# A two-layer graph attention kernel: Wk on another queue, and the program order of every engine laid out in half-tile beats

**Profile.** One profiled execution on the slowest core, in us unless ns is written; L12 is line 12 of the kernel. 1 busy time (PEld: TensorE's weight loads), 2 busy tenths in 40 slices (PEclk: granted clock), 3 DMA queues, 4 the chain that ended last, 5 costly groups with the idle time before them and its releaser, 6 DMA issues. The chain is left out here.

```text
span 160.0 us, 2940 instructions; the slowest of 8 cores (155.3 to 160.0 us)
## 1 busy us (share of the span) xinstructions
PE 135.6 (85%) x956; PEld 84.5 (53%) x956; DVE 102.0 (64%) x331; ACT 97.3 (61%) x238; POOL 44.6 (28%) x57
## 2 busy tenths in 40 slices
PE   7636796999998999969999698899799799889940
PEld 7401143864573665447577365366547567437830
DVE  0000255687347768397757896969969545799983
ACT  0320063769979596765749859998939940236840
POOL 3202710325441502653250391500400010210232
PEclk9995579999999999999999999999999999999997
DMA  4979991000000000000000000000000000000212
GB/s 90 248 179 198 335 301 67 4 0 4 0 4 0 0 0 4 0 0 0 6 0 0 0 4 0 2 0 4 2 2 0 0 4 0 0 33 0 68 66 98
DMA packets 6074, 6.90 MB, mean 43 GB/s; under 512 B 1035, under 2 KB 4524, under 8 KB 6060
## 3 DMA queue, kind: packets, MB, share of 16 engines
q1 hardware_dynamic: 5040, 6.03, 12.5%
q10 hardware_dynamic: 1020, 0.69, 2.4%
HBM read 5.67 MB, written 1.05 MB: 42 GB/s over the span
## 5 line engine op out<-in xcount | busy, mean ns | idle before, releaser
L596 ACT ACTIVATE probs<-probs,shift 128x512 f32<-128x512 f32 x64 | 46.3, 728 | 12.4 <-DVE shift L737 12.1
L737 DVE CUSTOM_DVE_ANT_0 probs<-score_bank,mask_a 128x512 f32<-128x512 f32 x64 | 42.6, 682 | 10.7 <-issue 7.0
L607 ACT COPY pT<-ring 128x512 f32<-128x512 f32 x48 | 28.1, 585 | 18.4 <-PE ring L446 18.2
L446 PEld LDWEIGHTS ring<-ident,probs 128*128 128x128 f32 x256 | 28.2, 140 | 16.2 <-issue 13.2
L446 PE MATMUL ring<-ident,probs 128*128 128x128 f32 x256 | 35.9, 279 | 0.7 <-ACT pT L607 0.5
L434 PE MATMUL score_bank<-k_f,q_f 32*128 32x512 f32 x128 | 19.2, 670 | 5.2 <-DVE shift L737 4.2
L323 POOL COPY rden_wide<-rden 128x128 f32<-128x128 f32 x16 | 4.9, 304 | 48.2 <-DVE rden L755 48.1
L467 PE MATMUL o_bank<-pT,v 128*32 128x256 f32 x256 | 16.9, 385 | 0.0
L748 DVE COPY pT<-ring 128x512 f32<-128x512 f32 x16 | 11.0, 687 | 7.5 <-PE ring L446 7.5
L543 PE MATMUL ring<-rows,g_pT 128*128 128x256 f32 x64 | 15.3, 385 | 0.5 <-DVE pT L748 0.4
L338 POOL TENSOR_SCALAR mask_g<-adj_in 128x512 bf16<-128x512 int32 x8 | 15.5, 1934 | 0.7
(11 more groups left out here) (92 smaller groups left out, 174.7 us busy)
## 6 DMA issues: line engine op xcount, KB each, us to landing
adj_in<-in_adj SPq DMA_DIRECT2D x8, 256.0 KB, 8.6
xT_in<-in_xT SPq DMA_DIRECT2D x4, 256.0 KB, 10.1
rows<-in_x SPq DMA_DIRECT2D x2, 512.0 KB, 11.3
out_x<-g_p SPq DMA_DIRECT2D x4, 128.0 KB, 1.7
out_x<-adj_in SPq DMA_DIRECT2D x4, 128.0 KB, 1.7
wq<-in_Wq ACTq DMA_DIRECT2D x1, 256.0 KB, 6.3
wv<-in_Wv SPq DMA_DIRECT2D x1, 256.0 KB, 8.5
wk<-in_Wk ACTq DMA_DIRECT2D x1, 256.0 KB, 10.9
```

Of the source, the lines that this page charges most:

```text
L446: mm = pe.transpose(bank[:, t * P:(t + 1) * P], probs[n % PROB_BUFS][:, t * P:(t + 1) * P], ident[:])
L596: act.activation(masked, masked, ACT.Exp, scale=-1.0, bias=shift[:, n:n + 1], accum_out=den[:, u, j:j + 1]).then_inc(exp_done, 1)
L607: act.copy(pT[w % 2][:, j, :, half * P:(half + 1) * P], bank_of("turn", 0, n)[:].rearrange("p (t q) -> p t q", t=NT)).then_inc(act_took, 1)
L737: dve.tensor_tensor_reduce(probs[n % PROB_BUFS][:], score_bank[j][:], mask_a[b][:, t, :], -SCALE, BIG, ALU.add, ALU.min, shift[:, n:n + 1] ...
```

**Starting point.**

| what | value |
|---|---|
| time, median of 3 | 162.48 us (161.99 to 162.74) |
| the profiled execution | 162.04 us, span of its slowest core 160.0 us |
| spans of cores 0 to 7 | 157.6, 157.0, 158.7, 159.0, 157.1, 160.0, 159.6, 155.3 us |
| TensorE busy on the slowest core | 135.6 us (85% of the span) |
| VectorE, ScalarE, GpSimd busy | 102.0, 97.3, 44.6 us |
| TensorE busy from 0 to 26 us | 17.32 us of 26 |
| TensorE busy from 30 to 60 us | 28.90 us of 30 |
| granted TensorE clock, 12 to 20 us | 0.50 (1.2 GHz); 1.00 (2.4 GHz) before 10 us and after 22 us |

**Reference program.**

```python
# layer 0: 8 heads of 32
q, k, v = x @ Wq + bq, x @ Wk + bk, x @ Wv + bv
attn = softmax(where(adj > 0, q @ k.T / sqrt(32), -1e9))        # per head
x = layernorm(x + relu((attn @ v) @ Wo + bo))
# layer 1: graph attention
h = x @ W.T
e = leaky_relu(h @ a1 + (h @ a2).T, 0.2)
x = layernorm(x + elu(softmax(where(adj == 0, -1e9, e)) @ x))
```

**Patch.** Wk is asked for on SyncE's queue, directly behind xT, and bv and bo follow on the same queue. A round is split into two beats, and each operation of each engine has its own lag in beats. ScalarE and VectorE take projections at beats of their own, later than those at which TensorE writes them. V's second projection, the spread scales, the widening, the inversion of the sums, the second half of `weigh` and the stages of the second layer get beats of their own. `take_turned` is split as before, every fourth tile to VectorE.

```diff
-KEEP_WARM = {0: 8, 8: 16, 11: 4}
+KEEP_WARM = {0: 8, 16: 16, 22: 4}
+BEATS = 2
+TURN, TAKE_ACT, TAKE_DVE = (8, 7, 8)
+INVERT, WIDEN, SPREAD, TAKE_SCALES = (9, 11, 15, 15)
+SCORES, WEIGH, WEIGH_REST, NORMALISE = (0, 17, 18, 20)
+PROJECT_OUT, RESIDUAL, STATISTICS, DEVIATION, POWER, NORMAL, COLUMNS = (20, 22, 23, 26, 26, 31, 34)
+FIRST_QK, FIRST_QK_TAKEN = ((3, 6), (3, 4))
+FIRST_V, FIRST_V_TAKEN = ((6, 11), (6, 14))
+NEXT_QK, QK_TAKEN = ((28, 36, 48, 56), (30, 38, 48, 58))
+NEXT_V, V_TAKEN = ((64, 70), (66, 74))
+FOLD, FOLD_TAKEN, LOW_BO = (33, 33, 37)
+GRAPH, TAKE_F2 = ((94, 150), (94, 150))
+SCORE = ((8, 14, 24, 32), (10, 15, 20, 24))
+EXP = ((10, 17, 26, 36), (10, 16, 22, 28))
+TURN_GRAPH = ((16, 25, 37, 38), (16, 22, 27, 34))
+SUM = ((24, 32, 40, 56), (23, 28, 34, 40))
+ELU = ((24, 32, 40, 54), (22, 28, 34, 41))
+ADD = (126, 134, 158, 176, 184, 190, 198, 202)
-        TURN, INVERT, SPREAD, WEIGH, PROJECT_OUT = 4, 5, 7, 8, 10
-        GRAPH = (47, 75)
-        SCORE = ((0, 4, 8, 12), (1, 3, 6, 9))
-        EXP = ((5, 9, 13, 17), (5, 8, 11, 14))
-        SUM = ((12, 16, 20, 27), (11, 14, 17, 20))
-        FINISH = (63, 67, 79, 88, 92, 95, 98, 101)
-        FIRST_QK, FIRST_V = {2: 1, 3: 2}, {0: 4, 1: 6}
-        NEXT_QK, NEXT_V, FOLD = (14, 18, 24, 28), (32, 36), 16
...
 SyncE:
-            sp.dma_start(xT_in[0][:, 0, :], xT[0, 0:P, :]).then_inc(d_xT[0][0], 16)
-            sp.dma_start(xT_in[0][:, 1, :], xT[0, P:2 * P, :]).then_inc(d_xT[0][1], 16)
+            for c in range(FT):
+                sp.dma_start(xT_in[0][:, c, :], xT[0, c * P:(c + 1) * P, :]).then_inc(d_xT[0][c], 16)
+            sp.dma_start(wk[:], Wk.rearrange(by_feature, p=P)).then_inc(d_wk, 16)
             sp.dma_start(adj_in[0][:, 0, :], adj[0, 0:P, :]).then_inc(d_adj[0][0], 16)
             sp.dma_start(wv[:], Wv.rearrange(by_feature, p=P)).then_inc(d_wv, 16)
+            sp.dma_start(bv_all[:], ...).then_inc(d_bv, 16)
...
             sp.dma_start(wo[:], Wo.rearrange(by_feature, p=P)).then_inc(d_wo, 16)
+            sp.dma_start(bo_all[:], ...).then_inc(d_bo, 16)
...
 ScalarE:
             act.dma_start(bias_in[:, 1, :], bk).then_inc(d_bias, 16)
-            act.dma_start(wk[:], Wk.rearrange("(c p) n -> p c n", p=P)).then_inc(d_wk, 16)
-            act.dma_start(bv_all[:], ...).then_inc(d_bv, 16)
-            act.dma_start(bo_all[:], ...).then_inc(d_bo, 16)
...
 TensorE, in the loop over beats n:
-                scores(unit_at(n))
+                scores(unit_at(n - SCORES))
                 weigh(pair_at(n - WEIGH), 0)
-                weigh(pair_at(n - WEIGH - 1), 1)
-                turn(n - TURN)
+                weigh(pair_at(n - WEIGH_REST), 1)
+                turn(tile_at(n - TURN))
...
 ScalarE:
-                weights(n)
+                weights(tile_at(n))
...
-                take_scales(pair_at(n - SPREAD))
-                take_turned(n - TURN + 1)
+                take_scales(pair_at(n - TAKE_SCALES))
+                take_turned(tile_at(n - TAKE_ACT))
...
 VectorE:
-                take_turned(n - TURN)
+                take_turned(tile_at(n - TAKE_DVE))
                 invert(unit_at(n - INVERT))
-                normalise(pair_at(n - WEIGH - 2))
-                residual(row_at(n - PROJECT_OUT - 1))
+                normalise(pair_at(n - NORMALISE))
+                residual(row_at(n - RESIDUAL))
```

More of the change, by code:

```diff
@@ L24 @@
 PROB_BUFS = 8
-DVE_TAKES = 4
+DVE_TILES = (3, 7)
 DVE_MASKS = 2
 WARM_UPS = 12
-KEEP_WARM = {0: 8, 8: 16, 11: 4}
+KEEP_WARM = {0: 8, 16: 16, 22: 4}
[4 more added lines that the diff above has]
+PROJECT_OUT, RESIDUAL, STATISTICS, DEVIATION, POWER, NORMAL, COLUMNS = (20, 22, 23, 26, 26, 31, 34)
+ROW_APART = 4
+FIRST_QK, FIRST_QK_TAKEN = ((3, 6), (3, 4))
[6 more added lines that the diff above has]
+EXP = ((10, 17, 26, 36), (10, 16, 22, 28))
+RECIP = ((17, 26, 34, 42), (19, 24, 29, 37))
+TURN_GRAPH = ((16, 25, 37, 38), (16, 22, 27, 34))
+TAKE_GRAPH = ((16, 25, 36, 40), (16, 22, 28, 34))
+SUM = ((24, 32, 40, 56), (23, 28, 34, 40))
+ELU = ((24, 32, 40, 54), (22, 28, 34, 41))
+ADD = (126, 134, 158, 176, 184, 190, 198, 202)
+SPREAD2 = (134, 158, 176, 184, 190, 196, 202, 204)
+POWER2 = (136, 160, 174, 184, 192, 196, 202, 204)
+NORMAL2 = (157, 176, 185, 191, 197, 201, 205, 207)
 def build_program(nc, x, xT, adj, Wq, bq, Wk, bk, Wv, bv, Wo, bo, W1, a1, a2, out):
@@ L46, in build_program @@
     SCALE = float(HD) ** -0.5
-    ROUNDS = TILES + PER_B + 10
+    ROUNDS = BEATS * (TILES + PER_B + 12)
+    ROW_FIRST = BEATS * (PAIR + HG)
     IS_Q = (True, False, False, True)
@@ L145, in build_program, with tile_at, unit_at @@
         held = sem("held")
[L148 to L152, removed]
+        def tile_at(m):
+            n, rest = divmod(m, BEATS)
+            return n if 0 <= n < TILES and not rest else None
+        def unit_at(m):
+            n = tile_at(m)
+            return n // HG if n is not None and n % HG == 0 else None
         def unit(u):
@@ L157, in unit, with pair_at, row_at, graph_at @@
             return 2 * pair + k % 2, k // 2
-        def pair_at(n):
-            u = unit_at(n)
+        def pair_at(m):
+            u = unit_at(m)
             return u // 2 if u is not None and u % 2 else None
[L164 to L171, removed]
+        def row_at(m):
+            pair, k = divmod(m - ROW_FIRST, BEATS * 2 * PAIR)
+            return 2 * pair + k // ROW_APART if 0 <= pair < ROWS // 2 and k in (0, ROW_APART) else None
+        def graph_at(m):
+            return [(b, m - first) for b, first in enumerate(GRAPH) if m >= first]
+        def place_of(m, beats):
+            return beats.index(m) if m in beats else None
         def by_dve(n):
-            return n % DVE_TAKES == DVE_TAKES - 1
+            return n % PAIR in DVE_TILES
         def taken(n):
-            dve = (n + 1) // DVE_TAKES
+            dve = sum(by_dve(k) for k in range(n + 1))
             return dve, n + 1 - dve
@@ L185, in took @@
             return (dve_took, dve) if by_dve(n) else (act_took, act)
-        ROW_FIRST, ROW_APART = PAIR + HG, 2
-        TURN, INVERT, SPREAD, WEIGH, PROJECT_OUT = 4, 5, 7, 8, 10
-        COLUMNS = 7
-        GRAPH = (47, 75)
-        SCORE = ((0, 4, 8, 12), (1, 3, 6, 9))
-        EXP = ((5, 9, 13, 17), (5, 8, 11, 14))
-        TURN_GRAPH = ((8, 12, 18, 20), (8, 11, 14, 17))
-        SUM = ((12, 16, 20, 27), (11, 14, 17, 20))
-        ELU = ((12, 16, 20, 28), (12, 15, 18, 21))
-        FINISH = (63, 67, 79, 88, 92, 95, 98, 101)
-        FIRST_QK, FIRST_V = {2: 1, 3: 2}, {0: 4, 1: 6}
-        NEXT_QK, NEXT_V, FOLD = (14, 18, 24, 28), (32, 36), 16
         def at_stage(b, k, stage):
@@ L212, in ring_order @@
             for n in range(ROUNDS):
-                if tile(n - TURN):
-                    yield "turn", 0, n - TURN
+                if tile_at(n - TURN) is not None:
+                    yield "turn", 0, tile_at(n - TURN)
                 if pair_at(n - SPREAD) is not None:
@@ L219, in ring_order @@
                     yield "wo", 0, r
[L220 to L225, removed]
+                if n in FIRST_QK:
+                    yield "qk", 0, 2 + FIRST_QK.index(n)
+                if n in FIRST_V:
+                    yield "v", 0, FIRST_V.index(n)
                 if n in NEXT_QK:
@@ L246, in bank_of @@
             return ring[ring_place[use] % RING_BANKS]
-        def finish_at(n, behind):
-            r = FINISH.index(n) - behind if n in FINISH else -1
-            return r if r >= 0 else None
         def freed(name, b, i):
@@ L281, in _ @@
             by_feature = "(c p) n -> p c n"
-            sp.dma_start(xT_in[0][:, 0, :], xT[0, 0:P, :]).then_inc(d_xT[0][0], 16)
-            sp.dma_start(xT_in[0][:, 1, :], xT[0, P:2 * P, :]).then_inc(d_xT[0][1], 16)
+            for c in range(FT):
+                sp.dma_start(xT_in[0][:, c, :], xT[0, c * P:(c + 1) * P, :]).then_inc(d_xT[0][c], 16)
+            sp.dma_start(wk[:], Wk.rearrange(by_feature, p=P)).then_inc(d_wk, 16)
             sp.dma_start(adj_in[0][:, 0, :], adj[0, 0:P, :]).then_inc(d_adj[0][0], 16)
             sp.dma_start(wv[:], Wv.rearrange(by_feature, p=P)).then_inc(d_wv, 16)
+            sp.dma_start(bv_all[:], bv.rearrange("(a d) -> a d", a=1).to_broadcast([P, D])).then_inc(d_bv, 16)
             for t in range(1, NT):
@@ L290, in _ @@
             sp.dma_start(wo[:], Wo.rearrange(by_feature, p=P)).then_inc(d_wo, 16)
+            sp.dma_start(bo_all[:], bo.rearrange("(a d) -> a d", a=1).to_broadcast([HD + 1, D])).then_inc(d_bo, 16)
             sp.dma_start(rows[0][:], x[0].rearrange("(t p) d -> p t d", p=P)).then_inc(d_rows[0], 16)
@@ L358, in _ @@
             for n in range(ROUNDS):
[L359 to L364, removed]
+                widen(unit_at(n - WIDEN))
+                power1(row_at(n - POWER))
+                power2(place_of(n, POWER2))
+                layer, t = divmod((n // BEATS - 8) // HG, NT)
+                if n % (BEATS * HG) == 0 and layer == 0:
                     mask_attention(1, t)
```

(74 more changed lines are left out.)

**Estimate beforehand.** TensorE was taken to bound the kernel from about 26 to 140 us, with waits for data before that. 162.5 less 4.7 (start), 1.3 (beats) and 0 (tail) gave 156.5 us, range 153.5 to 160.0 us.

**Effect.** Faster: a run takes 9.3% less time than it did.

The changed kernel takes 147.86 us (median of 4, 146.08 to 148.89), against 162.61 us before (161.99 to 163.29); the ratio is 0.907, with a 95% interval of 0.896 to 0.918. The profiled execution has spans of 141.2 to 144.0 us, the slowest on core 7. These are lines of its page: busy time, and in 40 slices TensorE's busy tenths and its granted clock.

A forecast was written before the change was run, and what follows sets the result against it.

The forecast's parts named there:

- the start: Ahead of the steady work: Wk requested third on SyncE's queue lands sooner, giving 4.7 us on the slowest core.
- the beats: Steady work: they keep the work and nearly its order; about half of 2.5 us of waits goes, 1.3 us.
- the tail: Chain of graph softmax, sums and normalisation at the end: keeps nearly its rounds, so 0 us.
- every core would use Wk near 10 us: First projection by Wk: every core like core 7 or a little better, against 13.23 us on the slowest core before.
- the smaller figure: Start: core 7's span only 4.7 us shorter than core 5's, though its second scores came 6.4 us ahead; 4.7 taken.
- Late adjacency tiles: Start: adjacency tiles come one transfer later, but the first maximum did not wait for the first mask; at most 1 us.
- 4.2 us for maxima ahead of scores: TensorE, about 26 to 140 us: five waits for VectorE's maxima, forecast to stay whole.
- 2.5 us at the scales' transposes: TensorE's waits for ScalarE's copies and GpSimd's widening; with transposes later and widening earlier, about half, 1.3 us, goes.
- scores and turns keep their order: Steady work: reason given for the 4.2 us of waits ahead of scores staying.
- waits little: TensorE between about 26 and 140 us: bounds the kernel, with waits of 4.2 us and 2.5 us named.
- The way to slower: Reordered beats hold ring banks longer, 0.4 us in each of sixteen units, start gains nothing: 164 us; slower's chance 0.04.

**Why the prediction missed: the start was sized about right, the steady part was taken for full.**

The forecast was 156.5 us with a range of 153.5 to 160.0 us; the kernel takes 147.86 us. The direction was right. (The steady part below is the stretch from the third group of scores to the first transposes of the second batch's graph probabilities.) The sum was 162.5 less 4.7 us for the start, less 1.3 us for the beats, less nothing for the tail.

**The main cause** is the new order of instructions, not the queue. In the steady part it gave 7.75 us (111.31 to 103.56 us on nearly every core), and V's early projection ahead of it another 1.8 us. With the beats alone, and the old requests, the kernel took 153.03 us against 163.12 us: 10.1 us where 1.3 us had been forecast. The rest is the earlier start by the queue: with it alone the kernel took 157.07 us, 6.05 us less.

**The queue and the start: the mechanism was right, and the size about right.** The forecast was that every core would use Wk near 10 us, at full clock. With the queue alone they did at 8.1 to 10.4 us, and the sixteen matmuls took 1.9 to 2.0 us in place of up to 3.65 us. The forecast was 4.7 us; the 6.05 us measured has an interval of 4.4 to 7.3 us. The granted clock of the slowest core before was 0.50, the level of 1.2 GHz, from 12 to 20 us; it fell inside a wait of 3.78 us for Wk. In the changed kernel it stays at 1.00, the level of 2.4 GHz, up to 26 us on the slowest core, and Wk's matmuls took 1.93 to 1.96 us on all eight. On TensorE's clock, the Trainium skill says, in "TensorE: Matmul & The Clock Gate", section "What's actually happening", that a gate between the clock's source and the array passes pulses by how busy the engine has been; by that rule, the trace agrees.

**The start's price was cut for a reason that wasn't there.** Core 7 of the kernel before had started 6.4 us ahead of core 5, but ended only 4.7 us ahead, and the forecast took the smaller figure without saying where the difference had gone. Core 7 lost it to a fall of its clock at 108 us, which no other core had there: eight matmuls of a graph sum took 3.68 us there, and 1.99 us on core 5. Its steady part is 112.97 us for that reason alone, beside 111.3 us on the other seven; and with the queue alone no core gave anything back (111.28 to 111.35 us on all eight). Late adjacency tiles, for which the forecast allowed up to 1 us, cost 0.48 us ahead of the second scores on that run's slowest core, and 0.2 us in the steady part of one core of the changed kernel; whether their later request or a slow transfer made them late is not shown.

**"The beats keep the work and nearly its order", so 1.3 us: this step failed.** It priced the change by the list of TensorE's waits, 4.2 us for maxima ahead of scores and 2.5 us at the scales' transposes, and let the first stay "for scores and turns keep their order" and half of the second go. Measured, the 4.2 us went altogether (1.45 us of them ahead of the second scores) and of the 2.5 us 1.8 us stayed. Scores and turns do keep their order; but what makes the maxima late is VectorE's order. In the kernel before, VectorE stood 2.16 us at the copy of a projection that TensorE had yet to write, with maxima behind it, and TensorE then waited 1.47 us for the last of them. The Trainium skill, in "Perfetto Trace Analysis", section "Tensor Engine Instruction (MATMUL, LD_WEIGHTS)", calls VectorE, ScalarE and GpSimd strictly first-in first-out; by that rule, the trace agrees. With that copy and two others put back in the beat of their projection, and V's second projection in its old place, VectorE stood 2.94 and 1.49 us at two of them and the steady part took 2.74 us more. Each row of this table is the changed kernel with one thing put back:

| put back | steady, us | more, us |
|---|---|---|
| nothing | 103.56 | |
| takes of the second batch's projections, and V's second projection | 106.30 | 2.74 |
| places of the scales (inverting, widening, transposing) | 105.70 | 2.14 |
| first half of weighing (the product with V) ahead of a turn (a tile's transposes) instead of behind it | 105.52 | 1.96 |
| scales and weighing together | 107.65 | 4.09 |

Added up these are 2.74 + 4.09 = 6.83 of the 7.75 us, but they do not fall where the kernel before lost its time. From scores to scores, the kernel before took 0.43 us more than the changed one between the fifth and sixth, where the takes put back cost 1.01 us, and 0.54 us more between the ninth and eleventh, where the put-backs cost 1.45 us; 0.9 us of this is the scales', and in the kernel before, with V's second projection in its old place, TensorE did not wait at them there. On the other hand 0.59 us between the eleventh and twelfth scores, 1.20 of 2.17 us between the fifteenth and sixteenth (a graph sum with its transposes), and the fall from 5.56 to 4.74 us between the transposes of the second batch's columns and its first graph transposes came back with nothing that was put back. So about 5.1 us lie where the measured steps act, and about 2.6 us with the other lags (layer norms, second layer, the fold). None of those was put back by itself, so which of them did it stays open.

**TensorE was taken for full.** The forecast said that it "waits little" from 26 to 140 us. In the steady part it was idle for 9.72 us of 111.29, and is now idle for 4.67 us; 2.7 us more came out of what counts as busy. A part of that is weighing joined in one piece: split by a turn, it and the turn take 2.59 us, joined 2.45 us. The Trainium skill says, in "TensorEngine Tiling (Array Packing)", section "Key Properties", that a change of tiling mode makes the engine drain first; weighing writes tiles of 128x32 and turns of 128x128, and the split has two such changes more. The 0.14 us fits that, but no run here separates the drain from another cost of the switch.

**One projection of V ahead of the second scores: not priced at all.** On every core the stretch from second to third scores went from 6.68 to 4.70 us. The time ahead of the second scores had been idle, 1.45 us of it in a wait. From the first matmul by Wk to the second scores now takes 9.35 us on most cores, against 9.14 us with the queue alone, so the net gain is 1.8 us.

**The tail at nothing: right.** 16.04 us before and 15.82 us after, on the slowest cores.

**The way to slower did not happen, and its sum does not add up.** It priced 0.4 us in each of sixteen units and a start that gains nothing at 164 us; 162.5 + 6.4 is 168.9 us. No new wait for a ring bank appeared.

**What to carry to other kernels.**

Where several engines share a loop with fixed lags, look in each helper engine for instructions that stand waiting for an input while others that could run lie behind them; their cost turns up later and elsewhere, as the main engine's wait for something else. Place a copy out of PSUM behind the instructions that can run already, and a small operation with a slow producer behind a long one that needs nothing. And measure such changes between two marks inside the trace: that stretch repeated within 0.1 us from core to core wherever the clock held and no tile landed late (a late one added 0.2 to 0.4 us, and 1.5 us once), while whole times varied by 2 us with the first transfers.

**What the runs showed of the hardware.**

TensorE's clock can fall to its lower level behind a short lull in the middle of a full stretch, on one core and not on another with the same lull. The windows of core 7 of the kernel before, and its timeline at that place (columns of the windows: us, busy us of PE, PEld, DVE, ACT and POOL, granted clock, DMA share, GB/s):

```profile
106.00:108.00 2.00, 1.26 (x9) 0.62 (x6) 2.00 (x7) 2.00 (x7) 0.70 (x2) 1.00 0.00 0
108.00:110.00 2.00, 1.59 (x5) 1.28 (x5) 1.78 (x5) 1.23 (x4) 0.98 (x1) 0.62 0.01 4
110.00:112.00 2.00, 2.00 (x6) 1.25 (x4) 0.22 (x2) 0.00 (x0) 0.00 (x0) 0.52 0.00 0
```

```profile
108.46 3.68 PE L543 MATMUL ring<-rows,g_pT 128*128 128x256 f32 x8 [0.41 <-DVE pT L748]
```

Core 5 waits 0.40 us ahead of the same sum, was busy for 1.25 us of the same 2 us, and kept a granted clock of 1.00; the steady parts of the other seven agree within 0.04 us. Only this core lost its clock, and with it 1.7 us. In two more traces a longer lull, which the other cores did not have, stood ahead of the fall. With the copies of the projections put back, core 1 waited for scales that GpSimd had widened late:

```profile
27.00 0.41 PE L489 MATMUL ring<-ident,rden_wide 128*128 128x128 f32 x2 [2.09 <-POOL rden_wide L334]
```

It was at 0.58 and 0.57 from 28 to 32 us, behind two windows of 2 us in which TensorE was busy for 0.91 and 1.00 us. Of the 3.1 us by which its steady part was longer than on most cores, 1.5 us is the longer wait and 1.6 us, in the next unit, goes with the clock. With the queue alone, the slowest core fell to 0.52 from 20 to 22 us, behind a window with 0.62 us of work, and its third scores came 8.30 us behind the second instead of 6.68 us. So each of the three falls went with 1.6 to 1.7 us on one core, beside the stall's own length, and the time is that of the slowest core. How often a lull leads to a fall, these few traces do not show.
